# A decoder layer with token routing: subtractions moved to GpSimd, two schedules reordered, and products without a reader added on TensorE

**Profile.** One profiled execution on the slowest core, in us unless ns is written; L12 is line 12 of the kernel. 1 busy time (PEld: TensorE's weight loads), 2 busy tenths in 40 slices (PEclk: granted clock), 3 DMA queues, 4 the chain that ended last, 5 costly groups with the idle time before them and its releaser, 6 DMA issues.

```text
span 879.3 us, 17663 instructions
## 1 busy us (share of the span) xinstructions
PE 820.1 (93%) x6322; PEld 607.9 (69%) x6322; DVE 684.9 (78%) x1721; ACT 466.9 (53%) x1055; POOL 633.3 (72%) x631
## 2 busy tenths in 40 slices
PE   5789999999998999999999999999999999875896
PEld 4555666666665666676666766777569999875686
DVE  5678888887888878788797988765259889988774
ACT  3343554635454453545636445476668775643661
POOL 4378888797886979789898897978468434364235
PEclk9899999999999999999999999999999999997799
DMA  8000100000000001000000010043211010011102
GB/s 280 26 13 22 48 31 14 7 26 8 20 25 8 14 8 31 13 8 25 8 19 1 8 32 8 20 147 117 76 35 36 25 37 25 25 57 47 54 25 96
DMA packets 33207, 33.50 MB, mean 38 GB/s; under 512 B 3616, under 2 KB 28000, under 8 KB 33120
## 3 DMA queue, kind: packets, MB, share of 16 engines
q1 hardware_dynamic: 32352, 30.27, 11.3%
q0 software_dynamic: 768, 2.10, 0.8%
HBM read 24.46 MB, written 7.77 MB: 37 GB/s over the span
## 4 chain that ended last, share of the span: by engine, by line
PE 81%; DVE 8%; issue 4%; POOL 3%; ACT 2%; DMA 1%; SPq 0%; DVEq 0%; ACTq 0%; POOLq 0%
PE bank L630 35%; PE bank L703 16%; PE bank L722 14%; PE bank L670 6%; PE bank L635 3%; PE bank L734 2%; PE bank L861 2%; DVE W_f L1418 1%; PE bank L708 1%; DVE DR L1418 1%; DVE DEN L1352 1%; PE bank L838 1%; DMA ud<-sinS 1%; PE bank L684 1%; PE bank L823 1%
## 5 line engine op out<-in xcount | busy, mean ns | idle before, releaser
L509 POOL TENSOR_TENSOR SUM<-SUM,PT_f 128x512 f32<-128x512 f32 (+3 forms) x272 | 255.5, 964 | 32.0 <-PE bank L722 29.0
L970 ACT ACTIVATE PT_f<-bank 128x512 f32<-128x512 f32 x224 | 121.5, 594 | 135.5 <-PE bank L708 99.0
L703 PE MATMUL bank<-REG 64*128 64x512 f32 (+3 forms) x1152 | 147.5, 357 | 4.0 <-DMA MR<-MH 1.7
L1228 DVE CUSTOM_DVE_ANT_0 bank<-bank,later 128x128 f32<-128x128 f32 (+3 forms) x256 | 118.0, 516 | 8.1 <-PE bank L670 8.0
L703 PEld LDWEIGHTS bank<-REG 64*128 64x128 f32 x1152 | 96.5, 185 | 37.8 <-ACT PT_f L970 15.0
L1231 DVE TENSOR_REDUCE NM<-bank 128x1 f32<-128x512 f32 x128 | 82.0, 683 | 42.7 <-PE bank L670 42.7
L722 PE MATMUL bank<-PT_f,VV_f 128*64 128x512 f32 (+3 forms) x640 | 110.1, 474 | 0.0
L1519 POOL TENSOR_TENSOR REG<-RW_f,REG 128x512 fp32r<-128x512 f32 x64 | 82.5, 1297 | 35.5 <-ACT REG L916 35.5
L630 PE MATMUL bank<-XH,W_r 128*128 128x512 f32 x256 | 92.6, 413 | 9.6 <-POOL W_r L1519 9.6
L1544 POOL TENSOR_TENSOR RW_f<-RW_f,sinS 128x512 f32<-128x512 f32 x64 | 84.1, 1316 | 14.0 <-DVE RW_f L1200 13.7
L1519 POOL TENSOR_TENSOR W_r<-W_f,W_r 128x512 fp32r<-128x512 f32 (+1 forms) x56 | 64.0, 1146 | 28.5 <-ACT W_r L916 28.5
(11 more groups left out here) (210 smaller groups left out, 1996.9 us busy)
## 6 DMA issues: line engine op xcount, KB each, us to landing
W_f<-in_cw SPq DMA_DIRECT2D x16, 256.0 KB, 2.8
W_f<-in_Wq SPq DMA_DIRECT2D x16, 128.0 KB, 2.5
W_f<-in_Wk SPq DMA_DIRECT2D x16, 128.0 KB, 2.6
XR_f<-in_xT SPq DMA_DIRECT2D x8, 256.0 KB, 4.4
W_f<-in_Wv SPq DMA_DIRECT2D x8, 256.0 KB, 3.0
W_f<-in_Wo SPq DMA_DIRECT2D x16, 128.0 KB, 2.3
X<-in_x SPq DMA_DIRECT2D x2, 1024.0 KB, 8.9
W_f<-ud SPq DMA_DIRECT2D x8, 256.0 KB, 2.7
```

The source lines that it names most:

```text
L509: e.e.tensor_tensor(s, s, p_at(gp, c, kt, par), ALU.add).then_inc({"g": g_sum, "v": v_sum}[on], 1)
L703: i = e.matmul(ST[par][:, o:o + w], keys[rows, :], qs[rows, q0:q0 + w], start=k == 0, stop=k == 3 and not diag)
L970: e.activation(o[:, :], ST[par][:, :], ACT.Exp, scale=D ** -0.5).then_inc(a_exp, 1)
L1228: e.tensor_tensor_reduce(s, s, later[:, 512 - w:512], -1.0, -NEG, ALU.add, ALU.min, NM[gp % 2][:, col:col + 1]).then_inc(v_mr, 1)
```

**Old kernel.**

- median of 3 runs: 879.75 us (879.24 to 881.05)
- profiled execution, its own time: 881.12 us
- its span in the trace: 879.3 us
- mean granted clock: 0.974
- TensorE busy: 820.1 us (93%), 6322 products
- VectorE busy: 684.9 us (78%)
- ScalarE busy: 466.9 us (53%)
- GpSimd busy: 633.3 us (72%)

**Reference program.**

```python
x = layernorm(x + attn(x))                 # 16 heads of 64, rope, causal
x = layernorm(x + xattn(x, ctx))           # 16 heads, 77 keys
# feed-forward with routing
weights = x @ w_r + b_r
top_vals, _ = top_k(weights, s // 2)
selected = weights > top_vals[:, -1]
hidden = gelu(x @ W1 + b1)                 # h = 1024
blk = hidden @ W2 + b2
x = layernorm(x + where(selected, blk, x))
```

**Patch.** It has three parts. The subtraction `HL = H1 - HH` of batch 0 (eight pieces of 128x512) is issued by GpSimd and counted by a new semaphore g_hl; batch 1 keeps it on VectorE. Positions in the tables ENDS and FFN are changed: the hidden layer of batch 0 starts at -0.61 in place of 0.43, its subtraction follows at 0.44 in place of 0.70, and layer-norm pieces move (a11, b9). `hidden` and `second` wait for exactly the weights that they read (a count worked out from the list, in place of 28 and 36). At eleven pieces of the list TensorE first makes a number of products of bf16 zeros or of the counting constants, 384 or 256 columns wide, into a bank that is free then; nothing reads them. The memset that they need moves to the head of VectorE's program.

```diff
 ENDS: "u1": 3.8 -> 4.01, "u3": 6.54 -> 6.63, "m3": 6.66396 -> 6.85, "y6": 7.83 -> 8.01, "m7": 11.2406 -> 10.65
 FFN:  "h0": 0.43 -> -0.61, "hl0": 0.7 -> 0.44, "a11": 0.13 -> 2.09, "b9": 1.49 -> 1.4
+SPARE = {("pj", 0, 0): 22, ("mx", 0, 1): 10, ("turn", 0, 0): 10, ("tp", 11): 14, ("tp", 14): 16, ("lg", 1, 0): 8,
+         ("xg", 0, 1): 20, ("lg", 1, 2): 28, ("lg", 1, 3): 14, ("ps", 1): 10, ("id", 1): 10}
+            def spare(*piece):
+                many, early = SPARE.get(piece, 0), piece[0] in ("pj", "mx", "turn")
+                if many:
+                    if early:
+                        pe.wait_ge(v_late, 1)
+                        i, w = 0, 384
+                    else:
+                        pe.wait_ge(a_low, 2)
+                        i, w = (6, 256) if piece[1] == 1 and piece != ("lg", 1, 0) else (rings["t" if piece[0] == "tp" else "s"][0], 256)
+                        if i == 6:
+                            pe.wait_ge(v_pu, NU_X)
+                        else:
+                            pe.wait_ge(*over[i])
+                    for _ in range(many):
+                        e.matmul(bank[i][:, 0:w], later[:, 0:128] if early else oneB, later[:, 0:w], start=True, stop=True)
             def proj(gp, n):
+                spare("pj", gp, n)
...
             def hidden(b, m):
-                pe.wait_ge(g_ug, 28)
+                pe.wait_ge(g_ug, 2 * max(stage_no["wg", 0, k] for k in range(4)) + 2)
...
             def second(b, a):
-                pe.wait_ge(g_ug, 36)
+                pe.wait_ge(g_ug, 2 * max(stage_no["wg", 1, k] for k in range(4)) + 2)
...
             def second_low(b, a):
-                    pe.wait_ge(v_hl, 8 * b + k + 1)
+                    pe.wait_ge(v_hl if b else g_hl, k + 1)
...
         # VectorE
-            def lower_h(b, m):
+            def lower_h(m):
+                dv.wait_ge(a_g, 2 * (8 + m) + 2)
+                dv.wait_ge(p_pu, NU_X)
+                e.tensor_tensor(HL[1][m], H1[m % 4], HH[1][m].bitcast(F), ALU.subtract).then_inc(v_hl, 1)
...
+            e.memset(later[:, 0:384], 0.0).then_inc(v_late, 1)
             e.memset(T1[1][:, 0:128], 1.0).then_inc(v_aug, 1)
...
         # GpSimd
+            def lower_h(m):
+                po.wait_ge(a_g, 2 * m + 2)
+                if m < 3:
+                    po.wait_ge(p_sm, NSELF)
+                else:
+                    po.wait_ge(p_tp, 3 * NU_X)
+                e.tensor_tensor(HL[0][m], H1[m % 4], HH[0][m].bitcast(F), ALU.subtract).then_inc(g_hl, 1)
```

More of the change, by code:

```diff
@@ L65 @@
         "r14": 15.3, "g1lw1": 15.31, "g1ct1": 15.69, "s15": 15.74, "g1lg1": 15.75, "r15": 17.73}
-FFN = {"a9": -1.17, "s15": -0.6, "st7": -0.53, "a10": -0.52, "lw2": -0.51, "fl": -0.48, "r15": -0.47, "ct2": -0.36,
[5 rows of a table removed]
+FFN = {"a9": -1.17, "h0": -0.61, "s15": -0.6, "st7": -0.53, "a10": -0.52, "lw2": -0.51, "fl": -0.48, "r15": -0.47,
[5 rows of a table added]
 GROUPS = [(0, 4), (4, 6), (6, 7), (7, 8)]
@@ L467, in build @@
                                     "late"))
-        g_half, g_wqk, g_wv, g_wo, g_sin, g_lo, g_sum, g_ol, g_rs, g_ctx, g_nb = (
-            sem("g_" + n) for n in ("half", "wqk", "wv", "wo", "sin", "lo", "sum", "ol", "rs", "ctx", "nb"))
+        g_half, g_wqk, g_wv, g_wo, g_sin, g_lo, g_sum, g_ol, g_rs, g_ctx, g_nb, g_hl = (
+            sem("g_" + n) for n in ("half", "wqk", "wv", "wo", "sin", "lo", "sum", "ol", "rs", "ctx", "nb", "hl"))
         p_kt, p_mh, p_uh, p_sx, p_tp, p_pu = (sem("p_" + n) for n in ("kt", "mh", "uh", "sx", "tp", "pu"))
@@ L661, in max_group @@
             def max_group(gp, j):
+                spare("mx", gp, j)
                 for par in range(2):
@@ L676, in turn @@
             def turn(gp, c):
+                spare("turn", gp, c)
                 pe.wait_ge(d_id, 16)
@@ L766, in logits @@
             def logits(b, g):
+                spare("lg", b, g)
                 t0, t1 = GROUPS[g]
@@ L775, in places @@
             def places(b):
+                spare("ps", b)
                 pe.wait_ge(v_sl, SL * b + 2)
@@ L786, in which_token @@
             def which_token(b):
+                spare("id", b)
                 bk = take(("id", b), v_sl, SL * b + 15, of="x")
@@ L796, in turn_chosen @@
             def turn_chosen(b, k):
+                spare("xg", b, k)
                 pe.wait_ge(d_xg[b], 64)
@@ L854, in turn_p @@
             def turn_p(u):
+                spare("tp", u)
                 pe.wait_ge(g_xn, u + 1)
@@ L1145, in gelu @@
                     ac.wait_ge(p_tp, 3 * NU_X)
+                elif n < 12:
+                    ac.wait_ge(g_hl, n - 3)
                 else:
-                    ac.wait_ge(v_hl, n - 3)
+                    ac.wait_ge(v_hl, n - 11)
                 if b:
@@ L1504, in _ @@
             e.memset(ones[:, 0:1], 1.0).then_inc(v_one, 1)
-            e.memset(later[:, 0:384], 0.0).then_inc(v_late, 1)
             does = {"pj": rope, "ad": add_rope, "su": lambda *t: add_p(dv, "v", *t), "mx": max_group, "least": least, "put": put, "kt": lower_kv,
                     "mh": lower_m, "sx": least_x, "dn": sums, "tp": lower_p, "pu": add_pu, "den": reciprocals, "nrm": normalise, "op": add_out, "bias": bias,
-                    "x0": lambda k: lower_x(0, k), "xs": lambda k: lower_x(1, k), "tx": lower_x, "lns": ln_sums, "lnr": lambda p: last_rows(p) if is_last(p) else None, "hl": lower_h, "lw": logits,
+                    "x0": lambda k: lower_x(0, k), "xs": lambda k: lower_x(1, k), "tx": lower_x, "lns": ln_sums, "lnr": lambda p: last_rows(p) if is_last(p) else None, "hl": lambda b, m: lower_h(m) if b else None, "lw": logits,
                     "ct": counts, "sl": select, "ps": places, "id": which_token, "xg": lower_chosen, "pr": residual, "fl": finish}
@@ L1631, in _ @@
             does = {"qs": split_qk, "vs": split_v, "os": split_o, "pj": rope, "st": lower, "su": lambda *t: add_p(po, "g", *t),
-                    "nrm": lower_o, "lns": roots, "ctx": context, "gt": gather, "po": put_rows,
+                    "nrm": lower_o, "lns": roots, "ctx": context, "gt": gather, "po": put_rows, "hl": lambda b, m: None if b else lower_h(m),
                     "xw": split_x,
```

**Estimate beforehand.** No engine was taken to bound 750 to 837 us throughout; from 837 us TensorE alone is the chain. Gains of 2.5 + 2 + 2.5 + 1 = 8 us gave 871.5 us, range 864 to 879 us.

**Effect.** Faster: a run takes 0.54% less time than it did.

| | before | with the change |
|---|---|---|
| median | 880.51 us (20 runs, 876.96 to 884.4) | 875.47 us (20 runs, 873.08 to 879.75) |
| ratio | | 0.9946, 95% interval 0.9932 to 0.996 |
| profiled execution, its own time | 881.12 us | 873.96 us |
| span, mean granted clock | 879.3 us, 0.974 | 872.1 us, 0.989 |
| TensorE busy | 820.1 us, 6322 products | 831.2 us, 6484 products |

The change made the kernel 0.54% faster by the ratio, 4.8 us of 880.5 (the two medians differ by 5.0 us). The two profiled executions differ by 7.2 us: the one of the change is on the fast side of its own (873.96 us where the median is 875.47). Executions of one kernel spread by 7 us here, and the faster ones show the higher mean clock (873.12 us at 0.990, 878.91 us at 0.981), so landmarks of one trace can be off an average by a few microseconds.

What follows compares the result with a forecast made beforehand.

Steps and rivals of the forecast that it cites:

- the part of the sum that rested on TensorE's clock: Unread products keep TensorE's clock up: 2.5 us net between 780 and 842 us, plus 1 us at the start.
- The other part, 4.5 of the 8 us: Subtractions of batch 0 moved to GpSimd, 2.5 us, and its hidden layer placed earlier, 2 us.
- The unread products of the tail: Between 780 and 842 us, some four blocks of 1.15 us each, about 4 us, half hidden or given back: 2.5 us net.
- those of the start: Unread products at the kernel's start keep the clock up: 2.1 us seen, 1 us counted, as VectorE and GpSimd follow there.
- twelve products: Block at the start taking 5.50 us where six took 1.68 us later; the source of the 2.1 us, 1 us counted.
- free VectorE on the chain: Eight batch 0 subtractions, 5.6 us in all, leave busy VectorE for idle GpSimd; half counted, about 2 to 3 us.
- bring the second product of batch 0 ahead of the last block: Earlier hidden layer lets more of that product be done before 837 us: up to 9 us, 2 us counted.
- The strongest way to be slower: GpSimd's slower subtractions delay gelu buffers and batch 1's gather, and unread products overrun: some 4 us added, 884 us; slower 0.09.

**Why the prediction was right, and which of its terms were not.**

The forecast was 871.5 us from 879.75, a gain of 8 us (its terms add up to 871.75), with a range of 864 to 879 us. Measured were 4.8 us of gain, 875.47 us. The direction and the range held, and the part of the sum that rested on TensorE's clock was sound. The other part, 4.5 of the 8 us, did not come as forecast; that the time still lies inside is owed to a range 15 us wide.

**The main cause of the measured outcome is TensorE's clock.** With the unread products alone, in the old order and with the subtraction on VectorE, the kernel ran at a ratio of 0.994 (0.9919 to 0.996), 5.3 us faster, which is the whole of what the full change has (0.9946, 0.9932 to 0.996). The mean granted clock over the runs rose from 0.973 to 0.990. Without the unread products the new order and the GpSimd subtraction had 0.9976 (0.9954 to 0.9998) at a mean clock of 0.976. In the trace of before, TensorE waits 1.5 to 5 us at a time between 750 and 820 us, its clock falls to 0.50 behind some of those waits, and blocks of thirty products take 5.08 and 4.70 us where the first of them takes 3.57 us at 1.00 with the change. In the trace of the change no stretch of 4 us between 744 and 824 us is below 1.00. The Trainium skill, page "TensorE: Matmul & The Clock Gate", section "What's actually happening", describes this as activity releasing a lower default clock; the two levels in the traces here agree with it. The same section puts the penalty of the first, slow products at under 1% of a typical span. The products of the start are worth under 0.1% here by the ratios, which agrees; it was the later falls of the clock, behind waits in the tail, that had most of the gain.

**The unread products of the tail came as forecast; those of the start were priced from the wrong block.** The forecast gave 2.5 us to those of the tail and 1 us to those of the start. Those of the tail are worth 2.4 us within the change (kernel with the start's products alone: 0.9973) and 1.9 us when added to the kernel with none (0.9954 with the late ones alone against 0.9976). Those of the start are worth 0.3 to 0.7 us by the same two pairs, which these intervals cannot tell from nothing, nor from 2 us.

The forecast took its figure for the start from twelve products at 8.89 us, 5.50 us where twice the time of six later ones gives 3.4. Nothing hung on that block: what comes behind it waits for VectorE, and stands at the same time before and with the change (and at 23.11 us in the kernel with the unread products alone, where that block ran at the upper clock):

```profile
23.17 0.50 PE L670 MATMUL bank<-REG 64*128 64x512 f32 x2 [2.32 <-DVE RW_f L1213]
```

```profile
23.21 0.50 PE L695 MATMUL bank<-REG 64*128 64x512 f32 x2 [1.10 <-DVE RW_f L1246]
```

The 2.0 us by which the trace of the change leads at 50 us arise in the products from 27.5 us on, which ran at 0.50 before and at 1.00 with the change. The same 4 us, before and then with the change:

```profile
28.00:32.00 4.00, 4.00 (x21) 4.00 (x21) 0.20 (x1) 0.60 (x1) 0.00 (x0) 0.50 0.00 1
```

```profile
28.00:32.00 4.00, 4.00 (x39) 3.52 (x38) 1.01 (x3) 1.72 (x3) 0.12 (x1) 1.00 0.00 1
```

Over all eight traces the clock falls there in the three kernels without unread products at the start and in one of the five with them; in the other four the transfer to the tile MR, at 48.28 us before, comes 2.0 to 3.0 us earlier. Why the ratios show less than that is open.

**That the order and the GpSimd subtraction give another 4.5 us on top was the step that failed.** They were to free VectorE on the chain (2.5 us) and bring the second product of batch 0 ahead of the last block (2 us). Alone they give 2.1 us (0.2 to 4.0). On top of the unread products they give nothing that can be seen (0.994 with the old order and VectorE, 0.9946 with the new order and GpSimd). With both parts adding up, 0.9976 times 0.994, the ratio would have been 0.9916; 2.6 us of 880 are missing, which is about as much as these intervals can resolve. The traces show where they go.

First, no product was brought ahead. In every trace TensorE makes eight transposes of the gathered tokens of batch 1 and then 240 products until the last block ends, before as with the change; before, they come in pieces with waits of 0.25 and 1.30 us between them, with the change in one piece. The earlier hidden layer saves those waits and no products.

Second, once batch 0's hidden layer is placed earlier, TensorE has nothing left to do while the gather of batch 1 runs. Its wait for the gather is 0.2 us before and 3.54 us with the change, and behind it the clock is at 0.66 and 0.50 from 824 to 832 us, at a place where none of the eleven groups of unread products stands. The profiled executions of the two kernels and of the six variants, from the hand-over of batch 1's counts to TensorE on:

| kernel | order | wait for the gather, us | lowest clock of a 4 us stretch after 824 us | hand-over to end of last block, us | first gather issue to the same end, us |
|---|---|---|---|---|---|
| before | old | 0.20 | 0.71 | 51.7 | 45.5 |
| unread products alone | old | none | 1.00 | 49.8 | 42.8 |
| the change | new | 3.54 | 0.50 | 50.9 | 44.6 |
| late unread products alone | new | 3.55 | 0.50 | 50.7 | 44.3 |
| subtraction back on VectorE | new | 2.95 | 0.60 | 50.4 | 43.4 |
| no unread products | new | 3.05 | 1.00 | 48.1 | 41.7 |
| those of the start alone | new | 3.17 | 1.00 | 48.4 | 42.0 |
| wait for the gather filled | new | 0.22 | 1.00 | 48.1 | 41.8 |

With the clock up behind 824 us, the new order needs 1.4 to 1.7 us less than the old one; with the clock lost, 0.6 to 1.1 us more. (The old order with unread products is one trace, with a dip to 0.70 of its own from 816 to 820 us.) The wait as such costs nothing: with 3.05 and 3.17 us of it and the clock at 1.00 the stretch is as short as with the wait filled, because the transposes need the gathered tokens in any case. The loss is the clock of the products behind it: from the first gather issue on, the three traces with the lower clock need 1.6 to 2.8 us more than the one with the wait filled. With 28 unread products put into the wait the kernel had 0.9911 (0.9878 to 0.9944), close to the 0.9916 of the sum, and the same transposes and products took 2.8 in place of 5.2 us. The place of the loss is shown by these traces; that it is the whole of the missing 2.6 us is likely and not shown, since the intervals are 2.5 to 6 us wide.

**The GpSimd subtraction as such.** Six of the eight took 1.26 to 1.29 us against 0.70 us on VectorE, as forecast (1.3 and 0.70). The Trainium skill, page "GPSIMD Engine Reference", section "Engine selection", has GpSimd about two times slower for elementwise operations with two inputs; the trace has 1.8 times. With the subtraction alone put back on VectorE the kernel had 0.9954 (0.9933 to 0.9975), 0.7 us slower than the change: 2 to 3 us were forecast. The traces agree with the small size: from the hand-over of the counts of batch 1 to the first issue of its gather it takes 6.4 us in all five kernels with the subtraction on GpSimd and 7.0 us in the two with the unread late products and the subtraction on VectorE, so at most 0.6 us of VectorE's freed 5.6 us lay on the chain there. Without unread products nothing is gained there: 6.2 us before, 6.4 us with the subtraction on GpSimd.

What the forecast left out is a collision. The two subtractions ahead of the gather took 1.81 and 1.73 us, and next to them, on the chain, two comparisons of VectorE took 2.37 us. Before, with GpSimd idle there, the same two took 1.28 us. The change, then before:

```profile
815.91 2.37 DVE L1489 TENSOR_TENSOR W_f<-RBC,sinS 128x512 bf16<-128x512 f32 x2
```

```profile
822.37 1.28 DVE L1456 TENSOR_TENSOR W_f<-RBC,sinS 128x512 bf16<-128x512 f32 x2
```

All five kernels with the subtraction on GpSimd have 2.36 or 2.37 us there, the three with it on VectorE 1.28 or 1.29. So 1.1 us of what the move freed on the chain was paid back on the chain.

**The strongest way to be slower did not happen.** It was that slower subtractions hold up the gather that GpSimd issues behind them. In the trace of the change the last subtraction ahead of the gather ends at 819.42 us, and the issue at 819.59 us was released by VectorE:

```profile
817.69 1.73 POOL L1656 TENSOR_TENSOR W_r<-W_f,VV_r 128x512 fp32r<-128x512 f32 x1
819.59 1.08 POOL L1647 DMA_INDIRECT SUM<-xd,IDS  x1 [0.17 <-DVE RBC L1496]
```

The margin is 0.17 us.

**What to carry to other kernels.**

Before counting on a faster clock and a better order at once, look at what TensorE still has to do during each wait after the reordering: work moved forward leaves a hole behind. The wait itself may cost nothing, where what follows needs the awaited data anyway; the clock of what follows can. After placing unread products in the waits of one order, read the waits again in the new order and move them along. Price a slow block only after checking that what comes behind it waits for it and not for another engine. An operation moved to an idle engine can slow its neighbours, so look at what runs beside it in its new place. A difference of half a per cent between kernels whose clock changes from run to run needs ten and more runs; one pair of traces here said 7.2 us where the ratio over twenty runs each says 4.8.

**What the runs showed of the hardware.**

Whether the clock falls in a given wait differs from kernel to kernel and from run to run. The wait for the gather was 3.0 to 3.6 us in the five kernels with the new order and without its filling. Behind it the clock fell to between 0.50 and 0.60 in the lowest stretch of 4 us in three of the traces (the change, the subtraction on VectorE, the late places alone) and stayed at 1.00 in the two without late unread products, where the clock had only just risen at 820 to 824 us (0.86 and 0.72 there). A block of thirty products behind a wait of 3 us at 780 us took 5.08 us in the trace of before and 3.56 us in the trace of the kernel without unread products, though TensorE had made the same products from 764 us on in both and waited 2.99 and 3.12 us:

```profile
783.30 3.56 PE bank L635 x30
```

The Trainium skill, page "TensorE: Matmul & The Clock Gate", section "What's actually happening", says of the start of a kernel that the point of transition depends on the phase in which the first products land and varies between runs of the same kernel. The spread here agrees that it varies; no run shows the reason. The kernel without unread products ran from 873.62 to 882.1 us in 12 runs, mean clocks 0.971 to 0.982, the one with the unread products alone from 874.1 to 876.54 us in 6. That filled waits narrow the spread does not follow: the change ran from 873.08 to 879.75 us, and with the gather's wait filled too from 869.3 to 876.22 us.

In the trace of the start's unread products alone the clock was at the lower level again at 24 to 28 us, and in part from 48 to 56 us. In the other four traces with the same products it was at 1.00 from 16 us to 60 us, and in all three without them it fell between 24 and 32 us. Filling the early waits made the fall rarer and did not rule it out.

In the first microseconds the clock column of the profile can mislead. Before, it has 1.00 from the start, while the products of 512 columns at 9 to 14 us come 0.43 us apart, as they do in the trace of the change at 0.50; from 16 us on they come 0.23 us apart.

VectorE and GpSimd slowed each other where each had a 128x512 operation with two inputs at the same time: 1.76 in place of 0.68 us for one comparison on VectorE, 1.81 and 1.73 in place of 1.27 us for the subtractions on GpSimd.
